# A macaron layer of experts, attention, experts: one pair of batches after the other through the experts, and attention's first loads and statistics moved into the experts block before it

**Profiler page.** How to read it: one execution, slowest core, us unless ns; L and a number is a source line. 1 busy time by engine, 2 the same in 40 slices (tenths; PEclk the granted TensorE clock), 3 DMA queues, 4 the chain that set the end, 5 groups by cost and what they waited for, 6 DMA issues and landing times. The chain is left out here.

```text
span 1833.6 us, 28906 instructions
## 1 busy us (share of the span) xinstructions
PE 1517.8 (83%) x10384; PEld 1082.7 (59%) x10384; DVE 1161.1 (63%) x3582; ACT 766.3 (42%) x1380; POOL 480.3 (26%) x453
## 2 busy tenths in 40 slices
PE   3268999999923888988999889888833899999997
PEld 2157888888823434453445444543332788888886
DVE  6766465555433877778776877786366855555552
ACT  2134454454411154543554445444611534444542
POOL 2021544444331012101211121112102134444442
PEclk9579999999966698998799889986965999999998
DMA  2813343444232233432333233423022324334432
GB/s 92 278 59 82 55 96 82 93 93 91 34 68 63 61 96 80 86 77 86 83 72 75 92 78 67 86 70 66 1 93 82 81 59 87 80 78 93 93 70 24
DMA packets 87435, 146.83 MB, mean 80 GB/s; under 512 B 10816, under 2 KB 71104, under 8 KB 84160
## 3 DMA queue, kind: packets, MB, share of 16 engines
q1 hardware_dynamic: 62720, 110.91, 22.5%
q0 software_dynamic: 24576, 34.10, 11.5%
HBM read 98.31 MB, written 50.59 MB: 81 GB/s over the span
## 5 line engine op out<-in xcount | busy, mean ns | idle before, releaser
L1557 ACT ACTIVATE expo_a<-bankB_a 128x1024 f32<-128x1024 f32 (+3 forms) x384 | 298.9, 811 | 302.2 <-PE bankB_a L1491 299.8
L912 ACT ACTIVATE act_f<-up 128x512 f32<-128x512 f32 x256 | 153.0, 598 | 425.4 <-PE up L820 425.4
L1474 PE MATMUL bankA_a<-sk_a,sq_a 63*128 63x512 f32 (+3 forms) x768 | 252.0, 463 | 63.5 <-DVE first_top_a L1622 22.1
L837 PE MATMUL down<-w_hi,h_hi 128*128 128x256 f32 x1024 | 297.8, 291 | 0.0
L837 PE MATMUL down<-w_lo,h_hi 128*128 128x256 f32 x1024 | 290.1, 283 | 0.0
L837 PE MATMUL down<-w_hi,h_lo 128*128 128x256 f32 x1024 | 290.0, 283 | 0.0
L948 DVE TENSOR_TENSOR w_lo<-w_in,w_hi 128x256 fp32r<-128x256 f32 x288 | 121.5, 422 | 258.0 <-ACT w_hi L890 257.8
L1474 PEld LDWEIGHTS bankA_a<-sk_a,sq_a 63*128 63x128 f32 x768 | 119.7, 209 | 247.6 <-DVE first_top_a L1622 103.2
L954 DVE TENSOR_TENSOR h_lo<-act_f,h_hi 128x512 fp32r<-128x512 f32 x256 | 176.3, 689 | 84.4 <-ACT h_hi L914 84.4
L1399 POOL TENSOR_SCALAR_AFFINE_SELECT expo_a<-expo_a 128x512 f32<-128x512 f32 x128 | 81.3, 637 | 547.8 <-ACT expo_a L1557 547.8
L820 PE MATMUL up<-xs_hi,w_hi 128*128 128x512 f32 x512 | 206.3, 403 | 3.3 <-DVE xs_lo L932 3.3
(11 more groups left out here) (172 smaller groups left out, 2310.7 us busy)
## 6 DMA issues: line engine op xcount, KB each, us to landing
w_in<-in_L_ffn_w_dram SPq DMA_DIRECT2D x36, 1024.0 KB, 5.4
sq_a<-q_rows SPq DMA_DIRECT2D x32, 256.0 KB, 5.4
sk_a<-k_rows SPq DMA_DIRECT2D x32, 256.0 KB, 7.2
table<-row_n SPq DMA_DIRECT2D x4, 1056.0 KB, 8.1
table<-row_a SPq DMA_DIRECT2D x4, 1056.0 KB, 5.3
xin<-in_L_attn_x_dram SPq DMA_DIRECT2D x4, 1024.0 KB, 9.5
xin_a<-x SPq DMA_DIRECT2D x4, 1024.0 KB, 7.1
q_rows<-qk_hi_a SPq DMA_DIRECT2D x16, 256.0 KB
```

What stands on the lines that cost most here:

```text
L837: last = pe.matmul(down[:, q, 0:C], h[:, k, cut], w[:, slot, j, :], start=(j == 0 and m == 0), stop=(j == J - 1 and m == len(terms) - 1))
L912: act.activation(act_f[:, j % 2, :], up[:, j % 2, :], ACT.Gelu)
L1474: pe.matmul(bankA[:, k, 0:k1 - k0], sq[rows, g % NS, h % 2, qt * P:(qt + 1) * P], sk[rows, g % NS, h % 2, k0:k1], start=True, stop=True).t ...
L1557: ringB.emptied(act.activation(ex[:, i % NX, p:G:2, 0:HALF - cols(i)], bankB[:, p, :, 0:HALF - cols(i)], ACT.Exp, scale=SCALE))
```

**Timings so far.**

| what | us |
|---|---|
| time, median of 3 runs | 1832.57 (1830.31 to 1838.18) |
| profiled execution: its time, its span | 1835.69, 1833.6 |
| TensorE busy | 1517.8 |
| VectorE busy | 1161.1 |
| ScalarE busy | 766.3 |
| GpSimd busy | 480.3 |

**Reference program.**

```python
def _layernorm(x, axis=-1, eps=1e-05):
    m = jnp.mean(x, axis=axis, keepdims=True)
    v = jnp.var(x, axis=axis, keepdims=True)
    return (x - m) / jnp.sqrt(v + eps)

def _L0_attn_ref(x, W1, b1, Wp, bp):              # x (4, 1024, 256), 16 heads of d = 16
    h = x @ W1 + b1                               # W1 (256, 768)
    h = jnp.swapaxes(h.reshape(B, S, H, 3 * d), 1, 2)
    q, k, v = (h[..., :d], h[..., d:2 * d], h[..., 2 * d:])
    w = jnp.einsum('bhqd,bhkd->bhqk', q, k) / dk
    mask = jnp.tril(jnp.ones((S, S), dtype=x.dtype))
    w = jax.nn.softmax(w * mask - (1.0 - mask) * NEG_BIG, axis=-1)
    a = jnp.einsum('bhqk,bhkd->bhqd', w, v)
    a = jnp.swapaxes(a, 1, 2).reshape(B, S, E)
    return a @ Wp + bp

def _L0_ffn_ref(x, gate_w, w1, w2):               # w1 (8, 256, 1024), w2 (8, 1024, 256)
    cap = int(EXPERT_CAPACITY * T / E)            # 256 of a batch's 1024 tokens for each expert
    scores = jnp.einsum('BTC,CE->BTE', x, gate_w)
    probs_et = jnp.transpose(jax.nn.softmax(scores, axis=-1), (0, 2, 1))
    top_p, top_idx = jax.lax.top_k(probs_et, cap)
    xin = jnp.take_along_axis(x[:, None, :, :], top_idx[..., None], axis=2)
    h = jax.nn.gelu(jnp.einsum('BElC,ECH->BElH', xin, w1), approximate=False)
    y = jnp.einsum('BElH,EHC->BElC', h, w2) * top_p[..., None]
    return jnp.zeros((B, T, C), x.dtype).at[b_idx, top_idx].add(y)

x = x + 0.5 * _L0_ffn_ref(_layernorm(x), gate_w, w1, w2)
x = x + _L0_attn_ref(_layernorm(x), W1, b1, Wp, bp)
x = x + 0.5 * _L0_ffn_ref(_layernorm(x), gate_w, w1, w2)
```

**Patch.** Within an experts block, all eight experts are taken for the first pair, and then in the opposite order for the second, so that one load in the middle serves both; there are 15 loads in place of 9, in alternating slots. The search of the second pair is spread over five units, three rounds in each, with the counts one step ahead of their readers, and two lists in place of three are made ahead of the units. The ring of hidden tiles has 5 places in place of 6. In the first block, attention's weights are loaded at load 8 and split in units 11 and 12, the first batch's rows are loaded once the first pair's last sums have landed, their statistics are made in units 12 and 13 and the rows normalised in unit 14. The end of the first block no longer waits for the last unit's sums: the load of the third batch in attention does. Attention begins with its clears; it has three stack places in place of four, and the second group's stack is loaded after the first `top`. The core of the diff:

```diff
-    HR = 6
-
-    LOADS = list(range(E)) + [0]
-    SLOT = [0, 1, 0, 0, 1, 0, 1, 0, 1]
-    USES = [(0, 0), (1, 0), (2, 0), (2, 1), (1, 1)] + [(n, p) for n in range(3, E) for p in range(2)] + [(E, 1)]
+    HR = 5
+
+    LOADS = list(range(E)) + list(range(E - 2, -1, -1))
+    SLOT = [n % 2 for n in range(len(LOADS))]
+    USES = [(n, 0) for n in range(E)] + [(n, 1) for n in range(E - 1, len(LOADS))]
     U = len(USES)
     UNITS = [(LOADS[n], p) for n, p in USES]
...
-    EARLY_LIST = 3
+    SECOND = E
+    AHEAD = 2
     HOTS, LISTS = {}, {}
-    for v in range(EARLY_LIST, U):
-        if v == EARLY_LIST:
-            u, spans, at = 2, [(0, 8), (8, 16)], 2
-        elif v == EARLY_LIST + 1:
-            u, spans, at = 2, [None] * 3 + [(0, 6), (6, 11), (11, 16)], 7
-        else:
-            u, spans, at = v - 2, [(0, 3), (3, 6), (6, 9), (9, 12), (12, 14), (14, 16)], 7
-        for j, span in enumerate(spans):
-            if span:
-                HOTS[u, j] = (v,) + span
-        LISTS[u, at] = v
-    TURN_AT = {u: 5 for u in range(U - 1)}
-    TURN_AT[EARLY_LIST - 1] = 6
+    for v in range(AHEAD, U):
+        for j, span in enumerate([(0, 3), (3, 6), (6, 9), (9, 12), (12, 14), (14, 16)]):
+            HOTS[v - AHEAD, j] = (v,) + span
+        LISTS[v - AHEAD, J - 1] = v
+    TURN_AT = 5
 
     DOWNS = [[(1, 6)], [(1, 7)], [], [(0, 0)], [(0, 1)], [(0, 2)], [(0, 3), (0, 4)], [(0, 5)]]
 
-    ROUNDS = {(n // J, n % J): n for n in range(DIGITS)}
-    LAST_ROUND = (DIGITS // J, DIGITS % J)
+    ROUNDS = {(n // 3, 1 + 2 * (n % 3)): n for n in range(DIGITS)}
+    COUNTS = {(u, j - 1): n for (u, j), n in ROUNDS.items()}
+    DONE = DIGITS // 3
+    TIES, FILL, RANK, PLACE = ((DONE, j) for j in range(4))
     FIRST_W1, FIRST_W2 = 5, 10
+    SPLIT, STATS, NORM = E + 3, E + 4, E + 6
...
+                if n == SECOND and entry is not None:
+                    entry_weights(entry, nc, sp)
+                if n == SECOND + 2 and entry is not None:
+                    last = max(u for u in range(U) if UNITS[u][1] == 0)
+                    sp.wait_ge(added[last % 2], dma_total(last))
+                    entry_rows(entry, sp)
+                    entry.second_added = (added[(U - 1) % 2], dma_total(U - 1))
...
+                if entry is not None and u == STATS:
+                    gate_rstd(entry.moments, pool, 0, c.power)
             add(U - 1)
-            for u in (U - 2, U - 1):
-                pool.wait_ge(added[u % 2], dma_total(u))
+            pool.wait_ge(added[U % 2], dma_total(U - 2))
+            if entry is None:
+                pool.wait_ge(added[(U - 1) % 2], dma_total(U - 1))
...
+                    if (u, j) in COUNTS:
+                        pe.wait_ge(r.index_ready, AHEAD + u)
+                        route_count(r, pe, 1, COUNTS[u, j])
+                    if (u, j) == TIES:
+                        pe.wait_ge(r.index_ready, AHEAD + u)
                         route_ties(r, pe, 1)
+                    if (u, j) == RANK:
+                        route_rank(r, pe, 1)
                     if (u, j) in LISTS:
+                        if u <= DONE:
+                            pe.wait_ge(r.tried, r.STAGES + (r.STAGES if u == DONE else 3 * (u + 1) + 1))
                         route_list(r, pe, LISTS[u, j], UNITS[LISTS[u, j]])
-                    if u + 1 < U:
-                        if j == TURN_AT[u]:
-                            turn_rows(u + 1, 0)
-                        if j == TURN_AT[u] + 1:
-                            turn_rows(u + 1, 1)
+                    if u + 1 < U and j in (TURN_AT, TURN_AT + 1):
+                        turn_rows(u + 1, j - TURN_AT)
                     for before, k in DOWNS[j]:
                         if u >= before:
                             multiply_down(u - before, k)
...
+                    if entry is not None and u == SPLIT:
+                        entry_weight_hi(entry, act, j)
...
-                    pieces = PIECES.get((u, j), [])
-                    n = ROUNDS.get((u, j))
-                    if (u, j) == LAST_ROUND:
-                        route_split(r, dve, 1)
-                    if n is not None:
-                        route_kept(r, dve, chain, 1, n)
-                    for piece_of in pieces[:1]:
-                        weight_lo(*piece_of)
-                    if n is not None:
-                        route_add(r, dve, chain)
                     hidden_lo(u, j)
                     if j == 1 and u:
                         scale(u - 1)
-                    if n is not None:
+                    if (u, j) in ROUNDS:
+                        n = ROUNDS[u, j]
+                        route_kept(r, dve, chain, 1, n)
+                        route_add(r, dve, chain)
                         route_next(r, dve, chain, 1, n)
-                    if (u, j) == LAST_ROUND:
+                        if n == DIGITS - 1:
+                            route_split(r, dve, 1)
+                    if (u, j) == FILL:
                         route_fill(r, dve, chain, 1)
-                    if (u, j) == (EARLY_LIST - 1, 0):
+                    if (u, j) == PLACE:
                         route_place(r, dve, chain, 1)
-                    for piece_of in pieces[1:]:
-                        weight_lo(*piece_of)
+                    for n, w, k in PIECES.get((u, j), []):
+                        weight_lo(n, w, k)
                     if (u, j) in HOTS:
                         v, first, last = HOTS[u, j]
                         route_hot(r, dve, UNITS[v], first, last)
                     if (u, j) in LISTS:
                         route_index(r, dve, LISTS[u, j], UNITS[LISTS[u, j]])
-                    if u + 1 < U:
-                        if j == TURN_AT[u]:
-                            rows_lo(u + 1, 0)
-                        if j == TURN_AT[u] + 1:
-                            rows_lo(u + 1, 1)
+                    if u + 1 < U and j in (TURN_AT, TURN_AT + 1):
+                        rows_lo(u + 1, j - TURN_AT)
+                        if j > TURN_AT:
                             gains(u + 1)
+                    if entry is not None:
+                        if u == SPLIT + 1:
+                            entry_weight_lo(entry, dve, j)
+                        if u == STATS:
+                            entry_stats(entry, dve, x1_chain, j)
+                        if (u, j) == (STATS + 1, 0):
+                            entry_moments(entry, dve, x1_chain)
+                        if u == NORM:
+                            entry_norm(entry, dve, j)
             scale(U - 1)
...
+def entry_weights(en, nc, sp):
+
+    NH, G, D = en.NH, en.G, en.D
+    HG, C = NH // G, en.s.C
+    sp.dma_start(en.W1_in.rearrange("p k h r -> p k (h r)"), en.W1.rearrange("(k p) n -> p k n", p=P)).then_inc(en.w_loaded, 16)
+    sp.dma_start(en.Wp_in, en.Wp.rearrange("(k p) n -> p k n", p=P)).then_inc(en.w_loaded, 16)
+    with nc.allow_non_contiguous_dma(reason="biases, a few hundred bytes each"):
+        for a in range(HG):
+            for part in range(2):
+                sp.dma_start(en.bqk[part * G * D:(part + 1) * G * D, a:a + 1],
+                             en.b1.rearrange("(a g s r) -> a s g r", a=HG, g=G, r=D)[a, part].unsqueeze(2)).then_inc(en.b_loaded, 16)
+        sp.dma_start(en.bv[:], en.b1.rearrange("(h r) -> h r", h=NH)[:, 2 * D:3 * D].unsqueeze(0).to_broadcast([P, NH, D])
+                     ).then_inc(en.b_loaded, 16)
+        sp.dma_start(en.bo[:], en.bp.unsqueeze(0).to_broadcast([P, C])).then_inc(en.b_loaded, 16)
+
+
+def entry_rows(en, sp):
+
+    sp.dma_start(en.xin, en.x1_v[0]).then_inc(en.x_loaded, 16)
+
+
+def entry_weight_hi(en, act, j):
+
+    if j == 0:
+        act.wait_ge(en.w_loaded, 32)
+        act.wait_ge(en.b_loaded, 16 * en.BIASES)
+    whole, hi, _ = en.SPLITS[j]
+    act.activation(hi, whole, ACT.Copy).then_inc(en.w_hi_ready, 1)
+
+
+def entry_weight_lo(en, dve, j):
+
+    if j == 0:
+        dve.wait_ge(en.b_loaded, 16 * en.BIASES)
+    whole, hi, lo = en.SPLITS[j]
+    dve.wait_ge(en.w_hi_ready, j + 1)
+    dve.tensor_tensor(lo, whole, hi.bitcast(F32), ALU.subtract).then_inc(en.w_ready, 1)
+
+
+def entry_stats(en, dve, chain, t):
+
+    m = en.moments
+    if t == 0:
+        dve.wait_ge(en.x_loaded, 16)
+    ins = dve.bn_stats(m.stats[:, t, :], en.xin[:, t, :])
+    if t == en.s.TT - 1:
+        chain.did(ins)
+
+
+def entry_moments(en, dve, chain):
+
+    m = en.moments
+    chain.pause()
+    for t in range(en.s.TT):
+        last = dve.bn_aggr(m.mv[:, t, :], m.stats[:, t, :])
+    chain.did(last)
+    chain.settle()
+    dve.tensor_scalar(m.ve[:], m.mv[:, :, 1], LN_EPS, None, ALU.add).then_inc(m.var_ready, 1)
+
+
+def entry_norm(en, dve, t):
+
+    m = en.moments
+    if t == 0:
+        dve.wait_ge(m.rstd_ready, 1)
+    ins = dve.tensor_scalar(en.xin[:, t, :], en.xin[:, t, :], m.mv[:, t, 0:1], m.rstd[:, t:t + 1], ALU.subtract, ALU.mult)
+    if t == en.s.TT - 1:
+        ins.then_inc(en.an_ready, 1)
...
-    NS = 4
```

(144 more changed lines are left out.)

27 lines of the change are left out of this document (11 added, 16 removed).

**Effect.** Run time stayed within half a per cent, up by 0.4%.

The changed kernel takes 1839.59 us (median of 20 runs, 1829.25 to 1850.63) against 1830.70 (20 runs, 1823.42 to 1838.59): ratio 1.004, 95% interval 1.0024 to 1.0057. It is slower by 0.4%, where 39 us less were forecast. The profiled execution has a span of 1846.8 us against 1833.6.

What follows compares the result with a forecast made beforehand. TensorE was taken to set the pace in the experts blocks and to stand idle in the bridge to attention. Savings of 33 us (bridge) and 6 (experts) make 39 off 1832.6: 1793 us, between 1776 and 1812.

Steps and rivals of the forecast that it cites:

- the bridge: From first experts block to attention, TensorE idle: load, statistics, weights' splitting and normalising leave the path, 33 us go.
- The splitting: Experts blocks: 6 x 16 more pieces at 423 ns, 41 us of VectorE time per block, in units with VectorE idle.
- the experts' term: Two experts blocks: search rounds thinned from eight to three a unit give back some 3 us per block, 6 in all.
- Thinning: Units 0 to 2, short of TensorE work: three search rounds a unit for eight, some 3 us back per block.
- lack of work in unit 0: Experts blocks: TensorE taken as busy 21.1 of 26 us in unit 0, with units 1 and 2 alike.
- The strongest rival: Experts blocks: VectorE's work no longer fits, TensorE waits 2.5 us in 13 units each; about 1865 us; chance of slower 0.04.

**Why the prediction was wrong.**

The forecast was 1793 us, 39 less than before: 33 from the bridge between the first experts block and attention, 6 from the two experts blocks. Measured were 9 more than before.

*The bridge was right.* TensorE's pause between the blocks lost the load, the statistics, the weight splitting and the normalising, as forecast: from the end of the last issued addition to the first turning of rows it fell from 33.9 to 3.8 us. From the last gelu of the first block to attention's first score products the profiled executions show 111.3 us before and 79.4 after, 31.9 less against 33 forecast.

*The splitting was right in the main.* Fifteen loads a block in place of nine were to hide in idle VectorE time. They do in the units without the search of the second pair's tokens: with 16 pieces each these take 24.39 us against 24.37. In the six units with the search they hide in part: making these low parts 16 columns wide shortened those units by 8.6 us over the two blocks.

*The step that failed is the experts' term.* It held that thinning the search of the second pair from eight rounds a unit to three would give TensorE time back. It costs time instead: the two blocks are 22.9 and 15.4 us longer, which eats the bridge's gain, and 33.0 us of that lie in units 0 to 5, which hold the search. The main cause is the order in the queues. In each round VectorE makes tries and TensorE counts them. The change puts the count of a round one step ahead of the round that reads it, straight behind that step's up products, while VectorE makes the tries behind the hidden tile of the step before and, in most of the units concerned, behind the scaling of the unit before (1.65 us). TensorE stood up to 2.0 us at such a count, and 11 us per block in the waits that the profile records. With the counts put one step later, and nothing else changed, units 0 to 5 of the two blocks fell from 180.9 and 178.5 to 166.1 and 165.9 us, 27.4 of the 33.0 that these units had lost, and the kernel took 1817.6 us, 1% less than before. Of the 27.4 us only 14.8 were idle time of TensorE. The other 12.6 were the same products taking less time, at a granted clock of 0.98 and 0.99 in the two blocks in place of 0.94 and 0.96; the forecast had no term for the clock. Load on VectorE was not the main cause: with the low parts made in units 1 to 5 cut to 16 columns and the rest left out, the wait of 2.0 us stayed and the kernel took 1831.6 us, 8 less than the changed one.

Thinning gave nothing back even in the right order: units 0 to 5 were still 2.4 and 3.2 us longer than before, and TensorE stood idle in them for 14.5 and 14.3 us, against 10.2 and 11.2 before. With the counts later it waited at the turning of rows instead (15.3 us in block 1, 4.9 before). The forecast had also read too large a lack of work in unit 0 (21.1 of 26 us busy): the first 6 us of its window lie ahead of that unit's first gelu, and in the unit itself TensorE was busy 24.9 of 28.0 us. The forecast compared busy shares (VectorE 101 of 180 us) and so could price load, not order: no row of it said when, within a step, a result is asked for and when it can be there.

The Trainium skill, "PSUM — Partial Sum Buffer", section "Engine vs sequencer instructions", says that VectorE's queue is strictly first in, first out and that TensorE's products start in program order. The trace agrees: none of the up products behind the count started in the 2.00 us in which it waited. The Trainium skill's "Perfetto Trace Analysis", section "Identifying Performance Opportunities", says that a gap that repeats on the engine that should be saturated can mean too few buffers; here a gap of 1.8 to 2.0 us repeated in units 0 to 4 for another reason, since moving the counts brought it to 0.34 us or less with every buffer as it was.

*A second cost was not foreseen.* In the first block GpSimd stood 16.1 us at attention's reciprocal deviations, ahead of the gather of unit 14. Unit 13 took 29.1 us in place of 24.4. With the deviations made one unit later it took 24.4; in the time of that kernel alone (1841.4 us) the 4.7 us cannot be seen. With both repairs the kernel took 1811.0 us, 18 above the forecast: in the profiled execution the two blocks were still 4.4 and 2.9 us longer than before, where 3 us less each were forecast.

*The strongest rival was half right.* It named the side, slower, and TensorE waiting for VectorE, but by overload in 13 units of each block (1865 us). Overload was found to have a small share only, and the waits stood in six units.

*What stays open.* TensorE's wait at the turning of rows (13.0 us in block 1, 4.9 before) stands behind the third round of a unit, and some splitting and one-hot pieces, in the trace; moving that round was not tried. Nor was the scaling moved. Which of the waits bring the lower clock is not shown: some were followed by it and some were not. Unit 12 of the first block is 1.3 us longer, in which the statistics and the low parts of attention's weights stand; that was not tried either.

**What to carry to other kernels.**

Work put beside a saturated engine is priced by its place in both queues, and not by busy shares alone: for each result that crosses, mark in the timeline when the reader's queue comes to it and when the writer's queue can have made it, with all that stands ahead. A reader moved earlier "to be ready" blocks everything behind it if the writer has not moved as well. A short wait of TensorE can cost more than its length, since the products after it may run at a lower clock, as here: compare the busy time of the same products too. And on an engine that also issues gathers, a wait for another engine belongs behind the gather that the next unit needs.

**What the runs showed of the hardware.**

Attention, whose code is the same in the five changed kernels and which has as many score products before (768), took from its first to its last score product 699.2 us before, 707.7 after, 708.7 with the counts later, 689.2 with the narrow low parts, 700.2 with the deviations later and 698.7 with both. The granted clock of 640 to 1320 us in them was 0.89, 0.87, 0.86, 0.90, 0.89 and 0.89, the long ones at the lower values. That spread of 19.5 us from one execution to another is larger than the 9 us of the result, while the experts' units 6 to 11 repeat to 0.05 us between the five changed kernels; so what a change does in the units is better read unit by unit than from one execution's span.
